# Attention probabilities normalised before the transpose, transposed values straight from TensorE, and inverse norms from ScalarE and a Newton step

## The edit

Each exponential now also adds up its row (`accum_out`), VectorE takes the reciprocals, and GpSimd multiplies all probabilities of the block by them before they are transposed. The values are then the stationary operand, so that TensorE gives the output transposed in `p_v`; the column of ones, the division by VectorE, four transposes and the copy `O` are gone. The power -1/2 becomes ln, exp with scale -0.5 and one Newton step (three small VectorE instructions). The mask of the scores is laid out in 128 rows, so that each bank takes it from another half of them. The lists of steps, the order of some loads and of the prologue, and the places of the table loads change too.

```diff
-SP_ORDER = [("shift_in", 0), ("mlp_in", 5), ("shift_v", 3), ("store", 8)]
-PE_ORDER = [("transpose_qk", 2), ("mlp_transpose", 6), ("values", 4), ("mlp_up", 6), ("score", 2),
-            ("transpose_out", 4), ("transpose_in", 0), ("transpose_p", 3), ("conv_back", 1), ("project_qk", 0),
-            ("project_out", 4), ("project_v", 0), ("mlp_down", 6)]
-ACT_ORDER = [("input_high", 0), ("copy_out", 4), ("copy_p_low", 3), ("softmax_exp", 2), ("copy_v", 0), ("square", 0),
-             ("mlp_high", 5), ("copy_qkt", 1), ("mlp_gelu", 5)]
+SP_ORDER = [("mlp_in", 5), ("shift_v", 3), ("store", 8), ("shift_in", 0)]
+PE_ORDER = [("transpose_in", 0), ("transpose_p", 3), ("conv_back", 1), ("project_v", 0), ("mlp_transpose", 5),
+            ("project_qk", 0), ("mlp_down", 6), ("values", 3), ("transpose_qk", 1), ("project_out", 3),
+            ("mlp_up", 5), ("score", 1)]
+ACT_ORDER = [("copy_out", 4), ("copy_qkt", 2), ("square", 1), ("mlp_gelu", 6), ("input_high", 0), ("rsqrt", 1),
+             ("copy_p_low", 3), ("copy_v", 0), ("mlp_high", 5), ("softmax_exp", 2)]
...
+POOL_ORDER = [("norm_z", 1), ("scale_k", 1), ("add_q", 0), ("mlp_rstd", 4), ("p_norm", 2), ("residuals", 2),
+              ("add_k", 0), ("rstd_z", 0), ("mlp_bias", 5), ("mlp_norm", 4), ("weights_low", 4)]
...
             def qk_read():
                 need(pe, squared, issued["project_qk"])
-                need(pe, o_done, issued["values"])
...
-                rows = ROWS if b == 0 else WINDOW
                 for a in range(2):
-                    nc.tensor.matmul(p_s[:, a * 512:(a + 1) * 512], mask_q[0:rows, :],
-                                     band[0:rows, :].unsqueeze(1).broadcast_to([rows, PAIRS, P]),
+
+                    rows, kind = (slice(0, P), 1) if b == 0 else (slice(a * WINDOW, (a + 1) * WINDOW), 0)
+                    nc.tensor.matmul(p_s[:, a * 512:(a + 1) * 512], mask_q[rows, kind, :],
+                                     band[rows, kind, :].unsqueeze(1).broadcast_to([rows.stop - rows.start, PAIRS, P]),
                                      start=True, stop=False, skip_group_check=True)
...
             def transpose_p(m, b, l, r):
-                need(pe, exp_done, m + 1)
+                need(pe, p_normed, m + 1)
...
-                qk_read()
+                v_read()
                 for h in range(HEADS):
+                    half, column = h % 2 * DH, h // 2 * P
                     for v, vals in ((0, Vs), (1, V)):
-                        at = (h // 4) * 512 + (h % 4) * VW
-                        last = nc.tensor.matmul(p_qk[v * DH:(v + 1) * DH, at:at + VW],
-                                                pT[:, m % 2, spot(h), v * WINDOW:(v + 1) * WINDOW],
-                                                vals[:, b, h, :], start=True, stop=True)
+                        last = nc.tensor.matmul(p_v[half:half + DH, column + v * WINDOW:column + (v + 1) * WINDOW], vals[:, b, h, :],
+                                                pT[:, m % 2, spot(h), v * WINDOW:(v + 1) * WINDOW], start=True, stop=True)
                 last.then_inc(pv_mm, 1)
-
-            def transpose_out(m, b, l, r):
-                need(pe, o_done, m + 1)
-                v_read()
-                for p in range(PAIRS):
-                    last = nc.tensor.transpose(p_v[:, p * P:(p + 1) * P], O[:, m % 2, p * P:(p + 1) * P], ident[:, :])
-                last.then_inc(ot_mm, 1)
...
+            def rsqrt(m, b, l, r):
+                need(act, clamped, m + 1)
+                need(act, rn_done, m - 1)
+                table("natural_log_exp_and_others")
+                nc.scalar.activation(guess[:, m % 2, 1, :], ss[:, m % 2, :], ACT.Ln).then_inc(logged, 1)
+                need(act, logged, m + 1)
+                nc.scalar.activation(guess[:, m % 2, 0, :], guess[:, m % 2, 1, :], ACT.Exp, scale=-0.5).then_inc(guessed, 1)
...
                     last = nc.scalar.activation(pS[:, m % 2, j, :], p_s[:, j * P:(j + 1) * P], ACT.Exp,
-                                                bias=nbias[:, m % 2, j:j + 1], scale=rn[:, m % 2, h:h + 1])
+                                                bias=nbias[:, m % 2, j:j + 1], scale=rn[:, m % 2, h:h + 1],
+                                                accum_out=den[:, m % 2, j:j + 1])
...
+            def newton(m, b, l, r):
+
+                first, step, correction = (guess[:, m % 2, i, :] for i in range(3))
+                need(dve, guessed, m + 1)
+                nc.vector.scalar_tensor_tensor(step, first, -0.5, first, ALU.mult, ALU.mult).then_inc(newton_done, 1)
+                need(dve, newton_done, 2 * m + 1)
+                nc.vector.tensor_tensor(correction, step, ss[:, m % 2, :], ALU.mult).then_inc(newton_done, 1)
+                need(dve, newton_done, 2 * m + 2)
+                need(dve, exp_done, m - 1)
+                nc.vector.scalar_tensor_tensor(rn[:, m % 2, :], correction, 1.5, first, ALU.add, ALU.mult).then_inc(rn_done, 1)
...
-                nc.vector.reciprocal(rden[:, :, :], ps[:, :, :, DH]).then_inc(rden_done, 1)
-                need(dve, rden_done, m + 1)
-                nc.vector.tensor_tensor(O[:, m % 2, :].rearrange("p (a h d) -> p a h d", a=2, h=4), ps[:, :, :, 0:DH],
-                                        rden[:, :, :].unsqueeze(3).broadcast_to([P, 2, 4, DH]), ALU.mult).then_inc(o_done, 1)
+            def recip(m, b, l, r):
+                need(dve, exp_done, m + 1)
+                need(dve, p_normed, m - 1)
+                nc.vector.reciprocal(rden[:, m % 2, :], den[:, m % 2, :]).then_inc(rden_done, 1)
...
-                nc.gpsimd.tensor_tensor(rn[:, m % 2, :], ss[:, m % 2, :], minus_half[:, :], ALU.pow).then_inc(rn_done, 1)
-
...
+            def p_norm(m, b, l, r):
+
+                need(pool, rden_done, m + 1)
+                nc.gpsimd.tensor_tensor(pS[:, m % 2], pS[:, m % 2], rden[:, m % 2, :].unsqueeze(2).broadcast_to([P, HEADS, P]),
+                                        ALU.mult).then_inc(p_normed, 1)
```

More of the change, by code:

```diff
@@ L36 @@
 NEG = -1e30
-VW = DH + 1
 TOTAL = LAYERS * NBLK
@@ L44 @@
 MT = CB * P
-ROWS = WINDOW + 1
-SP_ORDER = [("shift_in", 0), ("mlp_in", 5), ("shift_v", 3), ("store", 8)]
-PE_ORDER = [("transpose_qk", 2), ("mlp_transpose", 6), ("values", 4), ("mlp_up", 6), ("score", 2),
-            ("transpose_out", 4), ("transpose_in", 0), ("transpose_p", 3), ("conv_back", 1), ("project_qk", 0),
-            ("project_out", 4), ("project_v", 0), ("mlp_down", 6)]
-ACT_ORDER = [("input_high", 0), ("copy_out", 4), ("copy_p_low", 3), ("softmax_exp", 2), ("copy_v", 0), ("square", 0),
-             ("mlp_high", 5), ("copy_qkt", 1), ("mlp_gelu", 5)]
@@ new lines @@
+PE_ORDER = [("transpose_in", 0), ("transpose_p", 3), ("conv_back", 1), ("project_v", 0), ("mlp_transpose", 5),
[3 more added lines that the diff above has]
+             ("copy_p_low", 3), ("copy_v", 0), ("mlp_high", 5), ("softmax_exp", 2)]
+DVE_ORDER = [("copy_p_high", 16), ("conv_mean", 14), ("newton", 14), ("conv_before", 13), ("mlp_low", 18),
+             ("rotate_q", 13), ("mlp_stats", 17), ("mlp_add", 19), ("recip", 15), ("rotate_k", 13),
+             ("add_attention", 16), ("mlp_mean", 17), ("sum_squares", 13), ("conv_own", 0), ("mlp_hidden", 18),
+             ("conv_kernel", 11), ("input_low", 12), ("maxima", 14), ("conv_add", 13)]
@@ L85, in build_program @@
         ident = sb("ident", [P, P])
-        mask_q = sb("mask_q", [ROWS, P], BF16)
-        band = sb("band", [ROWS, P], BF16)
+        mask_q = sb("mask_q", [P, 2, P], BF16)
+        band = sb("band", [P, 2, P], BF16)
         minus_half = sb("minus_half", [P, 2 * HEADS])
@@ L130, in build_program @@
         rn = sb("rn", [P, 2, 2 * HEADS])
+        guess = sb("guess", [P, 2, 3, 2 * HEADS])
         t1 = sb("t1", [P, 2, 2 * INNER])
@@ L145, in build_program @@
         kernel_taps = sq[:, FTILES * P:2 * FTILES * P]
[L146 to L151, removed]
+        V = sb("V", [P, BLKS, HEADS, DH])
+        Vs = sb("Vs", [P, BLKS, HEADS, DH])
+        den = sb("den", [P, 2, HEADS])
+        rden = sb("rden", [P, 2, HEADS])
+        OT = sb("OT", [P, 2, PAIRS, P])
         mst = sb("mst", [P, CB, 6])
@@ L162, in build_program @@
                    hidden[:, :, :, :].rearrange("p a t n -> p (a t n)")]
-        w1_in = outs[:, :, :, :].rearrange("p o a n -> p (o a n)")[:, 0:LAYERS * 2 * HID].rearrange("p (l g n) -> p l g n", l=LAYERS, g=2)
+        w1_in = sb("w1_in", [P, LAYERS, 2, HID])
         def bank(name, n=1):
@@ L203, in build_program @@
         qk_mm, squared, ss_done, clamped, rn_done = (sem(n) for n in ("qk_mm", "squared", "ss_done", "clamped", "rn_done"))
+        logged, guessed, newton_done = (sem(n) for n in ("logged", "guessed", "newton_done"))
         q_rot, k_rot, q_added, k_added, k_scaled = (sem(n) for n in ("q_rot", "k_rot", "q_added", "k_added", "k_scaled"))
@@ L206, in build_program @@
         sim_mm, exp_done, pt_mm, pt_low, pt_high = (sem(n) for n in ("sim_mm", "exp_done", "pt_mm", "pt_low", "pt_high"))
```

(70 more changed lines are left out.)

## The computation

```python
DIM, DEPTH, HEADS, DIM_HEAD, WINDOW = 128, 2, 8, 64, 64      # x is 16 x 512 x 128
def local_attention(q, k, v):                 # windows of 64 queries see 128 keys
    ...
    sim = jnp.einsum('bhwid,bhwjd->bhwij', bq, bk)
    mask = (i < j) | (i > j + WINDOW) | (j == -1)
    sim = jnp.where(mask, -jnp.finfo(sim.dtype).max, sim)
    attn = jax.nn.softmax(sim, axis=-1)
    out = jnp.einsum('bhwij,bhwjd->bhwid', attn, bv)
    ...
def _layer(x, wqkv, qs, ksc, wo, lg, lb, w1, b1, w2, b2):
    h = shift_token(x)
    q, k, v = jnp.split(h @ wqkv, 3, axis=-1)
    q = l2norm(q) * qs                        # t / max(norm of t over its 64 elements, 1e-12)
    k = l2norm(k) * ksc
    q, k = rotary_xpos(q, k)
    o = local_attention(q, k, v)
    x = x + o @ wo
    h = layernorm(shift_token(x)) * lg + lb
    a, g = jnp.split(h @ w1 + b1, 2, axis=-1)
    return x + (a * gelu(g)) @ w2 + b2
```

## The kernel as it stood

| | before |
|---|---|
| time, median of 3 runs | 290.06 us (288.18 to 297.97) |
| time of the profiled execution | 288.52 us |
| its span, slowest core (all: 279.6 to 286.7) | 286.7 us |
| TensorE matmul busy | 223.7 us, 78% |
| VectorE busy | 182.0 us, 63% |
| ScalarE busy | 157.8 us, 55% |
| GpSimd busy | 156.4 us, 55% |

### One profiled run, no edit

One profiled execution on the slowest core, in us unless ns is written; L12 is line 12 of the kernel. 1 busy time (PEld: TensorE's weight loads), 2 busy tenths in 40 slices (PEclk: granted clock), 3 DMA queues, 4 the chain that ended last, 5 costly groups with the idle time before them and its releaser, 6 DMA issues. The chain is left out here.

```text
span 286.7 us, 5962 instructions; the slowest of 8 cores (279.6 to 286.7 us)
## 1 busy us (share of the span) xinstructions
PE 223.7 (78%) x2089; PEld 181.9 (63%) x2089; DVE 182.0 (63%) x408; ACT 157.8 (55%) x336; POOL 156.4 (55%) x157
## 2 busy tenths in 40 slices
PE   7097985946779889899699978969896997867264
PEld 2096873734568677777587757748775876766153
DVE  3773989684577778665857677566667666544211
ACT  2256321135474696696748668664956578655010
POOL 1503661676898987845664695756357456002030
PEclk9659997595787999999889999997998899999955
DMA  6897000003100002002100200030021022020100
GB/s 131 163 273 237 6 3 6 0 4 73 42 1 2 3 5 67 2 1 53 42 2 8 65 8 0 15 81 2 1 54 25 0 47 57 3 65 2 27 2 18
DMA packets 12853, 11.47 MB, mean 40 GB/s; under 512 B 5998, under 2 KB 10008, under 8 KB 12824
## 3 DMA queue, kind: packets, MB, share of 16 engines
q1 hardware_dynamic: 12824, 11.09, 16.1%
HBM read 5.78 MB, written 0.52 MB: 22 GB/s over the span
## 5 line engine op out<-in xcount | busy, mean ns | idle before, releaser
L1141 POOL TENSOR_TENSOR rn<-ss,minus_half 128x16 f32<-128x16 f32 x16 | 46.6, 2913 | 17.9 <-DVE ss L953 17.7
L690 ACT ACTIVATE pS<-p_s,nbias,rn 128x128 f32<-128x128 f32 x128 | 46.4, 473 | 0.4 <-DVE nbias L962 0.4
L1122 POOL TENSOR_TENSOR qk<-t 128x512 f32<-128x512 f32 x16 | 20.4, 1275 | 24.8 <-DVE t L932 24.8
L326 PE MATMUL p_qk<-wqkv,hT 128*128 128x512 f32 x96 | 28.3, 432 | 5.5 <-DVE hT L921 5.5
L957 DVE TENSOR_REDUCE nmax<-p_s 128x8 f32<-128x1024 f32 x16 | 19.6, 1225 | 13.6 <-PE p_s L488 13.6
L508 PE MATMUL p_qk<-Vs,pT 128*64 128x65 f32 x256 | 18.6, 227 | 11.0 <-ACT sq L656 10.9
L951 DVE TENSOR_REDUCE ss<-sq 128x16 f32<-128x1024 f32 x16 | 19.5, 1216 | 10.0 <-ACT sq L656 10.0
L508 PEld LDWEIGHTS p_qk<-Vs,pT 128*64 128x64 f32 x256 | 16.7, 141 | 14.2 <-issue 14.1
L648 ACT ACTIVATE hT<-p_small 128x128 fp32r<-128x128 f32 x16 | 4.4, 277 | 38.5 <-PE p_small L436 38.5
L326 PEld LDWEIGHTS p_qk<-wqkv,hT 128*128 128x128 f32 x96 | 17.8, 198 | 11.7 <-DVE hT L921 8.3
L928 DVE TENSOR_TENSOR t<-p_qk,tab 128x512 f32<-128x512 f32 x32 | 21.9, 686 | 4.9 <-PE p_qk L326 4.7
(11 more groups left out here) (127 smaller groups left out, 540.5 us busy)
## 6 DMA issues: line engine op xcount, KB each, us to landing
Vs<-V SPq DMA_DIRECT2D x28, 130.0 KB, 2.4
t<-in_wqkv_dram SPq DMA_DIRECT2D x1, 768.0 KB, 13.0
hidden<-in_wqkv_dram SPq DMA_DIRECT2D x1, 768.0 KB, 12.6
outs<-in_w_dram SPq DMA_DIRECT2D x2, 341.0 KB, 9.3
x<-in_x_dram SPq DMA_DIRECT2D x4, 128.0 KB, 7.5
wave<-in_wave_dram SPq DMA_DIRECT2D x1, 512.0 KB, 5.1
tab<-in_rope_dram SPq DMA_DIRECT2D x1, 512.0 KB, 10.5
back<-in_back_dram SPq DMA_DIRECT2D x1, 512.0 KB, 10.8
```

The costliest lines, as they stand in the source:

```text
L326: last = nc.tensor.matmul(out, weights(a), moving(b), start=(k == 0), stop=(k == 2))
L690: last = nc.scalar.activation(pS[:, m % 2, j, :], p_s[:, j * P:(j + 1) * P], ACT.Exp, bias=nbias[:, m % 2, j:j + 1], scale=rn[:, m % 2, h: ...
L1122: nc.gpsimd.tensor_tensor(qk[:, m % 2, 0:INNER], t1[:, m % 2, 0:INNER], t2[:, m % 2, 0:INNER], ALU.add).then_inc(q_added, 1)
L1141: nc.gpsimd.tensor_tensor(rn[:, m % 2, :], ss[:, m % 2, :], minus_half[:, :], ALU.pow).then_inc(rn_done, 1)
```

## On the chip

New time over old: 0.949, so faster.

The changed kernel takes 274.96 us (median of 5 runs, 272.76 to 277.97) against 289.79 us for the kernel before beside it. The ratio is 0.949, 95% interval 0.944 to 0.954: faster by 5.1%. In some executions the cores of one die, or of both, show a lower granted clock than the others and the time is some per cent longer; every ratio, and every measured time of the experiments, leaves such executions out.

The account below looks back on a forecast made before the run. The prediction took TensorE and a few hand-overs to it as the path. About 21 us of savings and 11 us of costs gave 290 - 21 + 11, about 280 us, range 268 to 293.

Parts of the forecast that it names:

- TensorE bounds the loop: In the loop TensorE is the fullest engine, 83 to 91% busy; the path goes through it and a few hand-overs to it.
- The transposes and masks, 8 and 3 us: On TensorE, four output transposes leave, 8 us over 16 passes; masks from separate row halves overlap, 3 us in 12 passes.
- The wait of the values for the squares, 10 us: Values no longer wait until squares are read out of the projection's banks: 7.1 us in 9 waits, about 10 us saved.
- a shorter drain: With values one slot earlier, the chain from probabilities to output shortens and the drain may lose some; no size given.
- GpSimd trades 2.9 for 2.1 us, no gain: GpSimd gives up 2.9 us of power for 2.1 us of multiplies, slightly less work, now between exponentials and transposes.
- Two matmuls on one half of the output rows, 6 us lost: Two matmuls of a head write the same output half, partly losing overlap of neighbours: 0.4 us a pass, 6 us.
- ScalarE's row sums and small steps, 5 us: ScalarE gets ln, exp and eight row sums, at most some 1.5 us a pass; later copies between TensorE's steps cost 5 us.

## Review

### Why the prediction of 280 us, range 268 to 293, was right in size and wrong in its parts

**The main cause.** The changed kernel is 5.1% faster because its output values land in a bank of their own, already transposed, which takes four transposes, VectorE's division and the wait for the projection's squares off the way to the output projection, and because the lists of steps were laid out anew for that shorter way. Neither half did it in the kernels that were run: the new value path under the old lists was 5.0% slower than the kernel before, with the new norms as well 6.1% slower (both partly at a lower clock), and the old value path under the new lists 18% slower. These had one hand-made placement each, so it is not shown that no other order would carry one half alone, and the mask, the order of loads and the prologue were never changed by themselves. Together they cut a pair of block passes in the second layer from 26.0 to 22.3 us. TensorE has 1.3 us less work in a pair, 1.3 us less idle time, and in these pairs no more stretches at a lower clock, which cost two of three pairs 1.7 us before. All of the loop's gain lies in the second layer's passes: by the median of the eight cores the ninth to the 16th pass took 81.6 us instead of 93.6, and the passes ahead of them 86.5 instead of 84.0.

**TensorE bounds the loop: half right.** The prediction read TensorE, 83 to 91% busy, as the engine on the path. Before, that fits the waits, though no run tested it. In the changed kernel four more transposes of 128x128 in every pass, 1.3 us of TensorE's time in four passes, lengthened four late passes by 0.2 us, and leaving out the row sums on ScalarE shortened them by 2.4 us. There the bound had moved to ScalarE's hand-overs. In the two passes before them the extra transposes did cost time, 23.3 us instead of 22.0.

**The transposes and masks, 8 and 3 us: sizes right, worth less.** The four transposes were 0.49 us, and a pair of masks fell from 0.53 to 0.32 us from start to start in passes that don't begin a sequence, and stayed at 0.53 us in one that does. But such work didn't count one for one: four more transposes in every pass cost 4.5 us over the whole kernel (278.2 against 273.7 us), not 8, and only 0.2 us in four late passes.

**The wait of the values for the squares, 10 us: wrong as a term.** The prediction took it off the sum as if nothing took its place. With the new value path and the old lists it went and waits of up to 1.6 us for the bank of the values came, ahead of the MLP. In the changed kernel TensorE waits 7.8 us in eight passes for the copy of the values, where it had waited 7.1 us in nine for the squares. A wait was exchanged for one as long.

**The new lists: not priced at all.** That was the step that failed. The sum went through removed instructions, and the lists appeared only as a shorter drain (which came: 60.6 to 57.0 us). The gain needs them, as the new steps under the old lists were slower than the kernel before, and they also cost: the low parts of the second layer's weights were moved to the end of a later slot, and the first gelu waited 4.3 us for them, with TensorE idle. With these low parts made early again the kernel took 268.2 us, a ratio of 0.923 instead of 0.949 and 0.942 in the changed kernel's two measurements, and the loop 162.9 us instead of 169.9.

**GpSimd trades 2.9 for 2.1 us, no gain: wrong.** The multiply took 1.9 us. But with the power left on GpSimd beside it the kernel took 285.4 us, ratio 0.981 instead of 0.942, about 11 us more. TensorE then waited 11.0 us in four passes for the scaled keys, 7.9 of them in two of the first passes. There GpSimd had first waited for VectorE and normalised a block of the input, and the power of 2.9 us and the scaling of 1.0 us came behind that, in series ahead of TensorE. A total of busy time hid that.

**Two matmuls on one half of the output rows, 6 us lost: wrong, nothing.** The values of one pass leave 32 matmul records, two for each of 16 calls. Before, they started within 0.94 us (155.71 to 156.65), in turn from a head's two calls, which write different halves. After, both calls of a head write one half, but the overlap isn't lost, it goes to the neighbouring head: four starts of the shifted values `Vs` are followed by four of `V`, twice what one head has, so two heads, whose results go to different halves, run side by side. All 32 start within 0.98 us from 154.17 on. Each is 0.2 us long and the next starts 0.03 us later on the mean, as before. The Trainium skill, page "TensorEngine Tiling (Array Packing)", section "Key Properties", says that different tiles of the array can work in parallel; the trace agrees.

**ScalarE's row sums and small steps, 5 us: the work was right, the price too low.** The eight exponentials grew from 2.8 to 3.5 us; with ln and exp of 0.22 us each that is 1.1 us a pass, less than the 1.5 us that was set as the upper bound. But the kernel without the sums took 266.3 us against 273.7, 7 us less for the sums alone, though the intervals of the two ratios (0.876 to 0.951, 0.922 to 0.962) overlap. In four late passes, where all cores agree, the sums cost 2.4 us.

So 21 less 11 gave 10 us, and 15 came. The errors had both signs: 10 us for a wait that was only exchanged, 6 us for an overlap that wasn't lost, 5 us for row sums that cost 7, nothing for the lists, nothing for the 11 us that the norms would have cost on GpSimd, and nothing for the stall ahead of the second layer. That the total came within 5 us of the measured time is luck in part.

### What to carry to other kernels

A removed wait or instruction in a kernel whose engines run fixed lists is a permission to reorder, not yet a gain: price the steps under the lists they will run in, and look which bank or buffer the moved output now holds and who wants it next. When work on one engine is exchanged, look at what it stands behind in that engine's list and who waits for its result, not at its share of the span. After a new order, look for the single long stall at the seams, here where weights for the next layer are prepared.

### What the hardware showed that was not expected

**Small VectorE instructions wait for a GpSimd one.** In the changed kernel's timeline:

```profile
135.38 2.34 POOL L1108 TENSOR_TENSOR tab<-tab,scl 128x1024 f32<-128x1024 f32 x1
135.59 2.16 DVE L961 TENSOR_SCALAR ss<-ss 128x16 f32<-128x16 f32 x1
```

The clamp of 16 columns, 0.18 us as a rule, took 2.16 us and ended when the table's multiply on GpSimd did. The variance step of the MLP norm went the same way, 169 ns median before and 663 after, beside a GpSimd instruction of 1.27 us at 154.21. The Trainium skill, page "SBUF — State Buffer", section "Who interferes with whom", says that a VectorE instruction in a two-port mode and a GpSimd one exclude each other for the whole instruction; the common ends agree with that, though the trace doesn't show an instruction's mode.

**TensorE's clock was lower right behind two thin stretches.** In the kernel before, one stretch in which TensorE was busy 1.82 of 4 us was followed by one with a granted clock of 0.63, partly at the lower of its two levels, 1.2 GHz instead of 2.4:

```profile
188.00:192.00 4.00, 1.82 (x12) 1.06 (x10) 3.69 (x11) 1.73 (x4) 2.24 (x4) 1.00 0.33 77
192.00:196.00 4.00, 3.36 (x40) 3.27 (x41) 2.57 (x5) 2.95 (x6) 3.28 (x3) 0.63 0.02 4
```

The second such place has TensorE busy for 2.09 us from 216 to 220 us and a granted clock of 0.57 in the next 4 us. The changed kernel had no such dip from 149 to 216 us. Two of the three pairs of passes before had such a dip and took 26.6 us; the one without took 24.9. The Trainium skill, "TensorE: Matmul & The Clock Gate", Part 1, says that the lower clock is the default and activity lifts it; the trace agrees in direction.

**The sum of an exponential's row cost 0.09 us,** the accumulator's read of 0.22 us being overlapped for the rest: (3.48 - 2.76) / 8.
